# Two-layer tower of 32 images on one core: the loop over images 2 to 29 written out as straight code on every engine

## The diff under test

The last iteration before the tail, image 30, was straight code already; now images 2 to 30 all are, on all four engines, with the same instructions in the same order. In the straight code `i` is a number, so every value waited for that depended on it is a constant.

```diff
     weave(part("att1", 0), (SPAN_A, [part("first", 2)]))
-    with eng.Fori(2, NB - 2) as i:
+    for i in range(2, NB - 1):
         a_round(i)
-    a_round(NB - 2)
     weave(part("att0", NB - 1), (SPAN_B, [part("middle", NB - 2)]), (SPAN_C, [part("last", NB - 3)]))
```

## The program it belongs to

```python
def reference(x, cls_tok, ...):
    h = _L0_tok_ref(x, ...)            # 3-level Haar bands, reweighed, merged again
    h = concatenate([cls_tok, h], axis=1)
    h = h + _L0_attn_ref(_layernorm(h), ...)   # 16 heads over 4 KV heads, q/k norm, ALiBi window of 128
    h = h + _L0_ffn_ref(_layernorm(h), ...)    # x quantised per token to fp8, 256 x 256, bias
    h = h + _L1_attn_ref(_layernorm(h), ...)   # 16 heads of 16, q/k layer norm, RoPE
    h = h + _L1_ffn_ref(_layernorm(h), ...)    # shared expert + top 2 of 8 routed experts
    return h
```

## Where the time went without the edit

| | |
|---|---|
| median of 3 runs | 6124.15 us |
| span of the profiled execution | 6135.6 us |
| mean granted TensorE clock | 0.879 |
| PE busy | 5165.2 us, 84% |
| PEld busy | 3767.9 us, 61% |
| DVE busy | 3323.9 us, 54% |
| ACT busy | 1643.1 us, 27% |
| POOL busy | 769.8 us, 13% |
| chain that ended last | PE 61%, DVE 25%, issue 9%, ACT 4% |
| DMA queues that carry instructions | 531 packets, 7.15 MB |

### Profiler output for the unedited kernel

The page is one execution under the profiler, slowest core; times in us unless marked ns, Lnnn a source line. Parts: engine busy times, 40 slices in busy tenths (PEclk is TensorE's granted clock), DMA queues, the critical chain, the costliest instruction groups (busy, mean ns, idle before and its releaser), DMA issues.

```text
span 6135.6 us, 101495 instructions
## 1 busy us (share of the span) xinstructions
PE 5165.2 (84%) x35108; PEld 3767.9 (61%) x35108; DVE 3323.9 (54%) x11156; ACT 1643.1 (27%) x3617; POOL 769.8 (13%) x1764
## 2 busy tenths in 40 slices
PE   4788888888888888888888888888888888888567
PEld 3566666666666666666666666666666666665255
DVE  4555555566555555664555556655555555554443
ACT  2232233222322332223223322232233222321100
POOL 1201111111011111110111111101111111000000
PEclk8888899988888999888889898888898988888677
DMA  1000000000000000000000000000000000000000
GB/s 52 4 3 5 3 5 4 5 5 5 3 5 3 5 4 5 5 5 3 5 3 5 4 5 5 5 3 5 3 5 4 5 5 3 3 1 4 24 0 0
DMA packets 19027, 34.42 MB, mean 6 GB/s; under 512 B 3102, under 2 KB 12560, under 8 KB 17856
## 3 DMA queue, kind: packets, MB, share of 16 engines
q1 hardware_dynamic: 10048, 18.85, 1.0%
q10 hardware_dynamic: 8448, 8.42, 0.5%
HBM read 18.78 MB, written 8.50 MB: 4 GB/s over the span
## 4 chain that ended last, share of the span: by engine, by line
PE 61%; DVE 25%; issue 9%; ACT 4%; DMA 0%; DVEq 0%; SPq 0%; POOL 0%; ACTq 0%; POOLq 0%
PE PS L678 60%; DVE t_mtok L1601 3%; DVE t_qkb L1586 2%; DVE t_qk L1471 2%; DVE PS L1480 2%; ACT t_h L1162 1%; DVE t_smalla L1403 1%; DVE t_mtok L1480 1%; DVE t_sq L1572 1%; DVE t_qr L1574 1%; DVE t_rsum L1641 1%; ACT t_qkb L1185 1%; DVE t_y L1499 1%; ACT t_qkb L1189 1%; DVE t_smalla L1404 1%
## 5 line engine op out<-in xcount | busy, mean ns | idle before, releaser
L678 PE MATMUL PS<-t_qk 128*86 128x214 f32 (+2 forms) x3072 | 709.7, 343 | 132.4 <-issue 128.3
L678 PE MATMUL PS<-t_shift,t_identb 128*128 128x256 bf16 (+4 forms) x2592 | 696.1, 270 | 0.0
L678 PE MATMUL PS<-t_qr,t_km 128*128 128x256 f32 x2048 | 647.2, 412 | 17.3 <-ACT t_pqlast L1250 17.3
L678 PEld LDWEIGHTS PS<-t_qk 128*86 128x86 f32 x3072 | 454.8, 183 | 247.0 <-issue 177.8
L1494 DVE SCALAR_TENSOR_TENSOR t_att<-t_relm,PS 86x470 f32<-86x470 f32 x512 | 327.1, 639 | 388.5 <-PE PS L678 349.5
L1202 ACT ACTIVATE t_att<-t_att 86x470 f32<-86x470 f32 x512 | 303.7, 593 | 865.5 <-DVE t_att L1494 828.9
L678 PE MATMUL PS<-t_qkb 128*128 128x256 bf16 (+3 forms) x2560 | 413.6, 289 | 129.9 <-ACT t_qkb L1189 66.9
L1480 DVE CUSTOM_DVE_ANT_0 PS<-PS,t_biasq 86x86 f32<-86x86 f32 (+2 forms) x1536 | 436.0, 352 | 86.7 <-PE PS L678 86.4
L678 PEld LDWEIGHTS PS<-t_qkb 128*86 128x86 bf16 (+2 forms) x2560 | 228.2, 133 | 336.7 <-issue 106.9
L678 PEld LDWEIGHTS PS<-t_qr,t_km 128*128 128x128 f32 x2048 | 349.2, 203 | 118.3 <-issue 25.9
L1628 DVE TENSOR_SCALAR t_km<-t_qr,t_headmask 128x256 f32<-128x256 f32 x512 | 193.8, 409 | 386.2 <-PE PS L678 385.3
(11 more groups left out here) (305 smaller groups left out, 9216.6 us busy)
## 6 DMA issues: line engine op xcount, KB each, us to landing
t_img<-in_x SPq DMA_DIRECT2D x32, 256.0 KB, 2.6
out_tokens<-t_osb ACTq DMA_DIRECT2D x32, 172.0 KB
out_tokens<-t_osb ACTq DMA_DIRECT2D x32, 85.0 KB
t_wq<-in_wq SPq DMA_DIRECT2D x1, 1024.0 KB
t_wo<-in_wo SPq DMA_DIRECT2D x1, 1024.0 KB
t_wq<-in_ew SPq DMA_DIRECT2D x1, 1024.0 KB, 6.9
t_wo<-in_ew SPq DMA_DIRECT2D x1, 1024.0 KB, 9.0
t_biasq<-in_ew SPq DMA_DIRECT2D x1, 1024.0 KB, 12.2
```

The lines of the kernel that those rows point to most:

```text
L678: return pe.matmul(o, l, r, start=start, stop=stop, skip_group_check=loose)
```

## Forecast, written ahead of the run

TensorE was taken to bound the rounds, busy 84% of the span. Between a gain of 75 us by whole rounds and 92 by the stop alone, 6124 - 84 = 6040 us, 8 times in 10 between 5995 and 6066.

## On the chip

New time over old: 0.9738, so faster.

The straight kernel takes 5971.97 us (median of 4 runs, 5942.94 to 5986.13) against 6129.41 us before (4 runs, 6120.77 to 6141.78): a ratio of 0.9738, 95% interval 0.9702 to 0.9774, or 157.4 us less. The forecast was 6040 us, between 5995 and 6066.

A forecast was written before the change was run, and what follows sets the result against it.

The forecast's parts named there:

- That the stop is on the path, and straight code has no new ones: At each loop end: TensorE's stop lies on the chain of waits; straight code takes away about 3.4 us per jump.
- The rival in which straight code arrives late: Longer code, read once, stops TensorE 4.5 us twice per round instead of once: 6245 us; slower was given 0.03.
- The stop, 27 x 3.4 = 92 us: At the 27 jumps back to the loop top: straight code saves about 3.4 us each, 92 us, all on the chain.
- The low clock falls on later work instead: After the seam: faster matmuls there, slower later; whole rounds of 172.8 against 175.6 us gain only 27 x 2.8 = 75 us.
- "I expect nothing from" the constants in the waits: Waits inside the loop count with registers and become constants: no gain, since the vector and scalar engines have slack.

## Afterwards

### Why the prediction was wrong in size

**The main cause.** At the end of each round TensorE jumped back to the top of the loop and stood still until the code there had been loaded. Straight code ended those stops: of the 177.6 us between the two profiled executions 105.3 are idle time of TensorE and 72.3 a higher clock, under which the same matmuls took less time. With TensorE's program alone made straight, and the other engines left in the loop, the kernel took 5987.8 us, ratio 0.9749, as good as the whole change at 0.9738; with the others straight and TensorE in the loop it took 6158.5, ratio 1.0035. With the loop kept everywhere and one instruction added to TensorE's, which names the coming jump, the 27 stops vanished and the kernel took 6012.9 us, ratio 0.9804. Each of the 27 stops before holds one packet of the DMA queue of instructions that follows TensorE's code, and with the jump named ahead no seam (the place between two rounds) holds one. The Trainium skill, "Runtime: NRT & Kernel Launch", section "Instruction fetch mechanics", says that code is fetched in sequence and a taken branch to code that isn't at hand waits for its fetch; by that, the stop belongs to the jump. The runs agree, and the profile shows its size here: 28 unexplained waits of 131.6 us before, one of 3.3 us after.

**That the stop is on the path, and straight code has no new ones: right.** The rival in which straight code arrives late would have shown as further unexplained stops of TensorE. There is one, of 3.3 us, in the whole run, and the kernel before has it too, as the 28th of its stops.

**The stop, 27 x 3.4 = 92 us: a little small.** It was sized at one jump and one seam, 4.50 against 1.14 us. The waits of the whole run give 131.6 - 3.3 = 128.3 us of stops gone and 28.0 - 4.7 = 23.3 us of waiting for VectorE's last addition in their place: 105.0 us, 3.9 for each of 27 jumps. The size of this term was short by 13 us.

**"The low clock falls on later work instead": this step failed.** The forecast saw that after the one straight seam a later stretch had the lower clock, took a single round of 172.8 us as what straight rounds would take, and so let the clock give back part of the stop: 84 us in all. In the straight kernel a round takes 168.95 us on average, and none of the 28 counted took as long as 172.8 (they took 166.2 to 172.1). The same 35108 matmuls kept TensorE busy 5092.9 us in place of 5165.2, and the mean granted clock rose from 0.879 to 0.892 of 2.4 GHz; between levels of 2.4 and 1.2 GHz this is 24.2% of the span at the low one before and 21.6% after. So the clock added 72.3 us to the 105.3 of idle time in the profiled executions, which differ by 177.6 us; between the medians it is 157.4. The one straight round had stood behind looped ones. It and the same round of the straight kernel, from image 29 to image 30, differ in the clock and hardly in idle time: TensorE was idle for 17.7 and 17.8 us, but busy for 155.1 at a granted clock of 0.88 and for 149.2 at 0.92 (first the kernel before, then the straight one).

```profile
5231.59:5404.39 172.80, 155.14 (x1066) 113.53 (x1067) 97.95 (x340) 50.41 (x112) 18.36 (x37) 0.88 0.01 3
...
5056.95:5223.96 167.01, 149.20 (x1067) 109.29 (x1067) 98.06 (x340) 50.42 (x112) 18.40 (x37) 0.92 0.01 3
```

What the forecast read is real in some rounds: at one seam of the straight kernel the 2.45 us won behind the seam were given back in the next stretch. But 15 of the 28 straight rounds take some 3 us less than the other 13, and TensorE is busy some 2 us less in them (149.3 against 151.6 in two of them). Why a round falls into one kind or the other isn't shown.

**What the clock gain hangs on: shown in part.** It goes with the stop: TensorE's busy time was 5077 to 5104 us in the three kernels without stops (all straight, TensorE straight, jump named ahead), and 5165 and 5174 in the two with the jump's stops. Putting 2.4 us of idle waiting into each seam of the straight kernel raised the busy time by 100 us. Idleness matters: the mean granted clock was 0.870 to 0.882 in every run on record of the kernels with TensorE idle at the seam for some 3 to 5 us, and 0.884 to 0.898 in every run of those in which it waits there for 1.6 us at most, added matmuls or not. But putting in 2.2 or 4.0 us of matmuls raised the busy time too, by 56 and 47 us beyond the added work in one profiled execution each; by the times of all runs it is 38 and 9 us, uncertain by some 32 and 24. Whether a delay without idleness costs clock is thus not settled, nor is the division.

**"I expect nothing from" the constants in the waits: right for the other engines.** With them straight and TensorE looped nothing was won. For TensorE's own waits it was not tested alone; the loop with its jump named ahead keeps all register waits and falls 0.7% short of the straight kernel. Part of that is a longer wait at the seam (47.6 us in all against 28.0); the rest wasn't taken apart.

### What to carry to other kernels

Look at the end of a loop's body for short stops of the bounding engine that nothing in the profile explains, count them against the jumps, and try that one engine alone: here straight code on it brought nearly all, and its jump named ahead in the loop three quarters. Take the size from the waits of the whole run, net of the wait that the stop hid, not from one seam. Where the clock is low for a part of each round, price a removed stop as a range that includes a clock gain too (here 72 us beside 105 of idle time), and don't take one round that happens to be straight as the pattern of all.

### What the runs showed of the hardware that was not expected

A jump back over a body of one round stopped TensorE for 128.3 / 27 = 4.75 us a time. The Trainium skill, "Advanced Engine Details and Errata", section "Control Flow Timing", gives about 108 ns for a compare-and-branch. The measured stop is over forty times that. With the jump named ahead, what stayed of it over straight code was (47.6 - 28.0) / 27 = 0.7 us, still more than 108 ns.

Rounds of the same instructions do not spread evenly: the neighbouring ones shown take 170.5 and 167.3 us in the straight kernel, 177.6 and 174.0 in the loop. With the jump named ahead they were the most regular: 21 in a row took 170.65 to 170.68 us. The straight kernel's runs are spread wider, 43 us from 5942.94 to 5986.13, than the 21 us of the kernel before.
